# Outputs of the second round's tiles issued on ACT's DMA queue

### What is the reference?

```python
Wt = W.T.reshape(order, vocab + 1, vocab)          # 4 tables of 1025 rows of 1024 f32
h = b
for k in range(order):
    h = h + Wt[k][ctx[..., k]]                     # four gathered rows for each token
h = h + tower(layernorm(h))                        # Win (1024->128), 4 layers, Wout (128->1024)
z = layernorm(h)
out = h + z @ Wffn.T + bias + sum_e w_e * (z @ A_e.T) @ B_e.T
```

### What does the change do?

ACT issues the stores of tiles 0 to 5, in steps 2 to 7 of the second round: the first half at the head of the step after the one in which it was finished, the second half after the refill of a gather slot. SyncE keeps the copies of token rows and the stores of tiles 6 to 63. Buffers, semaphores and the waits of VectorE stay as they are.

```diff
             def body(r):
                 for k in range(r.steps()):
-                    if r.end_late(k):
+                    if r.end_late(k) and r.n >= 2:
                         tau = STEPS * (r.p - 1) + k - 2
                         sp.wait_ge(e_out, 2 * tau + 2)
                         sp.dma_start(out[bass.ds(tau * P, P), HV:VOCAB], oh[:, :]).then_inc(s_out_b, 16)
-                    if r.end_mm(k):
+                    if r.end_mm(k) and (r.n >= 2 or k == STEPS - 1):
                         tau = STEPS * (r.p - 1) + k - 1
                         sp.wait_ge(e_out, 2 * tau + 1)
                         sp.dma_start(out[bass.ds(tau * P, P), 0:HV], h2[(k - 1) % 2][:, 0:HV]).then_inc(s_out[(k - 1) % 2], 16)
@@ block.scalar, body @@
+                    if r.n == 1 and k >= 2:
+                        act.wait_ge(e_out, 2 * (tau - 2) + 1)
+                        nc.scalar.dma_start(out[bass.ds((tau - 2) * P, P), 0:HV], h2[k % 2][:, 0:HV]).then_inc(s_out[k % 2], 16)
                     if r.layers and not r.ffn_first(k) and not (r.first and k == 1):
                         x_conv()
...
                     if k >= 2:
                         refill()
+                    if r.n == 1 and k >= 2:
+                        act.wait_ge(e_out, 2 * (tau - 2) + 2)
+                        nc.scalar.dma_start(out[bass.ds((tau - 2) * P, P), HV:VOCAB], oh[:, :]).then_inc(s_out_b, 16)
                     if r.ffn(k):
```

### What did one profiled run look like?

The page is one execution under the profiler, slowest core; times in us unless marked ns, Lnnn a source line. Parts: engine busy times, 40 slices in busy tenths (PEclk is TensorE's granted clock), DMA queues, the critical chain, the costliest instruction groups (busy, mean ns, idle before and its releaser), DMA issues.

```text
span 1832.7 us, 21134 instructions
## 1 busy us (share of the span) xinstructions
PE 1525.0 (83%) x6867; PEld 784.3 (43%) x6867; DVE 1340.4 (73%) x3224; ACT 519.1 (28%) x704; POOL 966.8 (53%) x989
## 2 busy tenths in 40 slices
PE   3478746754099889998999899989998999899999
PEld 2343313322045444544554455445544554455444
DVE  7555466573088878888888888878888888888553
ACT  4222221222033333333333333333333332222300
POOL 5636665444077756656665666565656665322100
PEclk8798867878599999999999999999999999999999
DMA  9979995335067747775776577657755775000011
GB/s 225 230 227 233 248 291 98 100 106 134 35 128 135 145 88 140 138 147 95 136 146 130 95 148 146 121 105 151 146 114 107 146 145 109 24 29 24 24 46 46
DMA packets 87029, 232.86 MB, mean 127 GB/s; under 512 B 9084, under 2 KB 23684, under 8 KB 86024
## 3 DMA queue, kind: packets, MB, share of 16 engines
q0 software_dynamic: 43776, 148.92, 45.7%
q1 hardware_dynamic: 34664, 78.40, 11.8%
q10 hardware_dynamic: 8480, 4.20, 0.8%
HBM read 193.73 MB, written 54.55 MB: 135 GB/s over the span
## 4 chain that ended last, share of the span: by engine, by line
DVE 29%; PE 22%; DMA 16%; POOL 15%; issue 10%; another core or an unknown queue 4%; ACT 3%; POOLq 0%; DVEq 0%; SPq 0%; ACTq 0%
DVE conv L1300 5%; POOL G L408 5%; DMA G<-comb_hi,idx_hi 4%; PE TF L894 4%; DMA G<-tok_wt,idx_sb 4%; DVE st_e L1132 3%; DVE AR L1274 3%; DMA out<-AR 3%; PE FW L705 3%; POOL rs_c L458 3%; POOL rs_f L458 2%; DVE ezT L1287 2%; ACT ezT L674 2%; PE FO L876 2%
## 5 line engine op out<-in xcount | busy, mean ns | idle before, releaser
L876 PE MATMUL FO<-we,ezT 128*128 128x512 f16 x1024 | 391.6, 382 | 0.0
L877 PE MATMUL FO<-we,ezT 128*128 128x512 f16 x1024 | 391.5, 382 | 0.0
L878 PE MATMUL FO<-we,ezT 128*128 128x512 f16 x1024 | 391.5, 382 | 0.0
L894 PE MATMUL TF<-fg,w 128*128 128x512 f32 x512 | 244.0, 599 | 0.0
L621 ACT ACTIVATE conv<-TC,par 128x512 f32<-128x512 f32 x64 | 49.8, 777 | 489.3 <-PE TC L705 488.5
L408 POOL DMA_INDIRECT G<-comb_lo,idx_sb x80 | 138.1, 1726 | 87.6 <-ACT G L538 36.0
L1300 DVE TENSOR_TENSOR_SCAN conv<-sm,conv 128x512 f32<-128x512 f32 x128 | 171.7, 1382 | 9.5 <-POOL conv L514 9.2
L408 POOL DMA_INDIRECT G<-comb_hi,idx_hi x96 | 158.2, 1648 | 34.8 <-issue 25.9
L669 ACT ACTIVATE fg<-F1a,b1p,sm 128x512 f32<-128x512 f32 x128 | 99.3, 776 | 226.9 <-PE F1a L801 226.5
L408 POOL DMA_INDIRECT G<-tok_wt,idx_sb x80 | 132.4, 1655 | 47.6 <-DMA G<-tok_wt,idx_sb 32.5
L456 POOL TENSOR_TENSOR ve_c<-mv_c,eps_t 128x4 f32<-128x4 f32 x64 | 15.1, 236 | 268.0 <-DVE mv_c L1138 267.7
(11 more groups left out here) (231 smaller groups left out, 2969.8 us busy)
## 6 DMA issues: line engine op xcount, KB each, us to landing
we<-tok_w SPq DMA_DIRECT2D x16, 1024.0 KB, 23.6
out<-AR SPq DMA_DIRECT2D x64, 256.0 KB, 4.3
out<-oh SPq DMA_DIRECT2D x64, 256.0 KB, 3.8
comb_hi<-tok_wt SPq DMA_DIRECT2D x6, 1024.0 KB
comb_lo<-tok_wt SPq DMA_DIRECT2D x6, 1024.0 KB
we<-ffn_wt SPq DMA_DIRECT2D x4, 1024.0 KB, 18.3
comb_hi<-tok_wt SPq DMA_DIRECT2D x2, 1028.0 KB
comb_lo<-tok_wt SPq DMA_DIRECT2D x2, 1028.0 KB
```

The source lines that it names most:

```text
L876: mm(FO[:, o], zh, we[:, v, 0, o], start=v == 0, stop=False)
L877: mm(FO[:, o], zh, we[:, v, 1, o], start=False, stop=False)
L878: last = mm(FO[:, o], zl, we[:, v, 0, o], start=False, stop=v == VC - 1)
L894: return mm(TF[:, :], w2[:, Lf, c, :], fg[:, c, :], start=c == 0, stop=c == FC - 1)
```

### How long did it take before?

| what | value |
|---|---|
| median of 3 runs (lowest, highest) | 1834.8 us (1834.56, 1841.73) |
| the profiled execution: own time, span of its profile | 1834.54 us, 1832.7 us |
| PE, DVE, POOL, ACT busy, share of the span | 83%, 73%, 53%, 28% |
| chain that ended last, its share in DMA waits | 16% |
| stores: out from AR, out from oh | 64 and 64, 256 KB each, median 4.3 and 3.8 us to landing |
| copies of token rows into comb_lo and comb_hi | 12 of 1024 KB and 4 of 1028 KB, on SyncE's queue |
| DMA in the 40 slices of 434 to 500 us | 20 to 27 GB/s in most slices after 449 us |
| PE, DVE, ACT and POOL busy from 447 to 500 us | 0 us each |
| a step of the second round after that stretch | about 20.9 us, of which PE is busy 20.8 us |

### What was predicted before the run?

The prediction took the second round's chain of waits, VectorE stalled for tile 0's store, as the bound: 1834.8 - 67.2 + 14 (stores) + 4 (gathers) = 1785.6 us; predicted 1785 us, between 1768 and 1815.

### Faster or slower?

New time over old: 0.9719, so faster.

The kernel after takes 1785.9 us (median of 4, 1781.01 to 1788.79) beside 1835.74 us before in the same comparison: a ratio of 0.9719, 95% interval 0.9688 to 0.9751. The forecast was 1785 us. The profiled execution of after took 1781.01 us, with a span of 1779.2 us; it is the fastest of the four.

The account below looks back on a forecast made before the run.

Parts of the forecast that it names:

- The stall is a queue order, worth 67.2 us: Second round: VectorE idles 433.49 to 500.75 us because tile 0's store stands behind sixteen copies on SyncE's queue; 67.2 us goes.
- ACT's issue comes at about 424 us and the store lands by 434: Second round, store of tile 0: ACT reaches its new issue at about 424 us, landing by about 434 us.
- Stores wait 3 to 4 us in some four steps, 14 us in all: Steps after the old stall: stores slowed beside running copies make writes of AR wait; 14 us added.
- Gathers hold GpSimd for 4 us: Steps after the old stall: gathers beside the copies hold GpSimd; 4 us added.
- The next round needs the copies only about 150 us later, so nothing is counted: Round after the second: it needs the copies, but only about 150 us later; 0 us added.
- The way to slower: ACT is held by its issues: ACT's new issues, both halves: held up to 39.8 us, activations waiting; 67.2 returns as about 80, 1848 us; slower 0.03.

### Why was the prediction right, and where its sum was not?

The main cause, as measured: in the kernel before, the store of tile 0 stood on SyncE's queue behind copies of token rows, and VectorE and with it the whole core waited 67 us for it; on ACT's queue the same store was issued at 423.5 us and that wait fell to 1.6 us. Some 15 us came back, because the copies then ran beside the gathers, and the profiled execution is 53.5 us shorter (medians 1835.74 and 1785.9 us).

- **The stall is a queue order, worth 67.2 us.** Right. From step 0 to step 2 of the second round the kernel after is 67.15 us shorter. When only the stores from AR were moved to ACT, the stall came back as 60.5 us before `oh` and the kernel took 1831.21 us; when only those from `oh` were moved, it stayed at 66.5 us (1837.85 us). With every store left on SyncE and the last copy of each table, of 257 rows, made in two, of 256 rows and of one, the stall was gone too: 1767.68 us.
- **ACT's issue comes at about 424 us and the store lands by 434.** Right: it was issued at 423.5 us and landed in 7.8 us.
- **Stores wait 3 to 4 us in some four steps, 14 us in all.** This step failed. It carried the slowing of a gather (11.3 us beside copies, 7.6 without) over to the stores from AR, for which VectorE waits. These landed in 7.1 us beside the copies, against 7.0 us in the steps after the stall before, and AR waited 1.6 us in all. The stores from `oh` did land 3.2 us later, in 8.4 us instead of 5.2, but VectorE waited for none of them. Why the stores from AR were hardly slowed, no run shows.
- **Gathers hold GpSimd for 4 us.** This term was too small. Gathers of whole rows went from 7.6 to 13.7 us, and GpSimd's waits for earlier gathers grew from 3.3 to 15.8 us in the last step of the second round and the step before it; those were 12.8 us longer. In the kernel after with the copies of 257 rows made in two as above, the copies were over by then, the gathers took 7.6 us and the time was 1767.14 us, so about 19 us of the kernel after hang on copies that ran too late. The two mis-sized terms, 14 for 1.6 and 4 for about 13, nearly cancel: that 1785 us was met within 1 us was luck.
- **The next round needs the copies only about 150 us later, so nothing is counted.** Right for the time: GpSimd waited for no copy. But another transfer came near: the copies ran until about 583 us, and the store of tile 6, the first one left behind them on SyncE's queue, landed 6.7 us before its buffer was written again. With a second piece of 257 rows in each table VectorE waited 95.2 us for this store, and GpSimd waited 49.1 us for a copy; the kernel after then took 1930.30 us.
- **The way to slower: ACT is held by its issues.** It wasn't: its issues of AR's stores took 338 to 397 ns. With the copies themselves on ACT's queue it was, for 142.5 us, and the kernel took 1890.8 us.
- **What the prediction didn't ask is why sixteen copies took 258 us.** The last copy of each table has 257 rows, and such a piece cost 37.9 us. That one row made the queue long; moving the stores only went around it.

### What carries over to other kernels?

When a transfer lands late, look at what stands ahead of it in its queue and at the DMA share beside the stall: a share near one sixteenth (6.4% here) says that a copy uses one engine, and its row count is the first thing to mend. Take the slow piece away before moving the transfers around it; here copying the 257th row by itself gave 70 us, the move of the stores 50, and both together no more than the first. A gain from overlapping a long copy must be charged for the gathers that run beside it, and for the first transfer that is still in the old queue.

### What did the runs show of the hardware?

- The number of rows of a copy sets how many DMA engines carry it. In the stall behind pieces of 257 rows the copies' queue filled 6.4% of the 16 engines, which is one engine, at 26 GB/s. A piece of 257 rows cost 37.9 us more than one of 256; pieces of 255 and 258 rows left no stall at all (1768.56 us); twelve pieces of 254 rows beside four of 263 cost 205.3 us more than twelve of 256 beside four of 257. The Trainium skill, "DMA: Bandwidth & Descriptors", section "Why a DMA increments its semaphore by 16 and not by 1", says that a copy runs on the largest number of engines up to 16 that divides the size of its slowest dimension on both sides; by that, 257 and 263 rows give one engine, 254 two, 258 six and 255 fifteen. The share of one engine and the times of these runs agree.
- An issue can hold the engine that makes it: 39.8 us for one store on SyncE, and 142.5 us for sixteen copies on ACT, during which ACT computed nothing. The store on SyncE had copies ahead of it in its queue; with none in ACT's queue, a store's issue there took at most 397 ns.
- Transfers on different queues still slow each other: beside the copies a gather of whole rows took 13.7 us instead of 7.6 and a store from `oh` 8.4 instead of 5.2, while the copies moved 10.5 GB/s instead of 26 and ended about 83 us later (583 instead of 500.7 us).
